# A decoder block on one core: the scan's input in a PSUM bank, and the sums over states on GpSimd

### What does this kernel compute?

```python
BC = x @ W_in + b_in
Bm, Cm = (BC[..., :N], BC[..., N:])                  # N = 16 states
dt = softplus((x @ W_dt1 + b_dt1) @ W_dt2 + b_dt2)
tmp = A * dt[..., None]
A_bar = jnp.exp(tmp)
B_barX = jnp.expm1(tmp) / tmp * dt[..., None] * Bm[:, :, None, :] * x[..., None]
def combine(e1, e2):
    a1, b1 = e1
    a2, b2 = e2
    return (a1 * a2, a2 * b1 + b2)
_, h = jax.lax.associative_scan(combine, (A_bar, B_barX), axis=1)
return jnp.sum(h * Cm[:, :, None, :], axis=-1) + D * x
```

### What was edited?

`bbar` is no longer written to one of two SBUF buffers but to one PSUM bank (`psB`), and the scan reads it there; with one bank, the next `bbar` waits for the scan before it. The bank is the one that `psY` had: the four matmuls per batch are gone, and GpSimd adds the fours in an SBUF tile, `ysum`, with three more additions per batch.

```diff
-U_LAG, PAIR_LAG, Y_LAG = -1.3, 2.5, 4.3
+U_LAG, PAIR_LAG = -1.3, 2.5
...
-        if n % 4 == 3:
-            add(1, t + Y_LAG, "pe", "y", n // 4)
...
-        bbar = sb("bbar", [128, 2, L])
+        ysum = sb("ysum", [128, L])
...
                         if i % 2 == 0:
-                            wait_earlier(pool, y_mm, p, i // 2, N // 4, 1)
+                            wait_earlier(pool, quad_done, p, i // 2, N // 4, 1)
                         pool.tensor_tensor(hpair[:, i % 2, :], hc[:, 2 * i % 4, :], hc[:, (2 * i + 1) % 4, :],
                                            ALU.add).then_inc(pair_done, 1)
-                        if i % 2:
+                        if i == 1:
+                            wait_earlier(pool, s1_done, p, 0, 1, 1)
                             pool.wait_ge(pair_done, nth(p, i, N // 2))
-                            pool.tensor_tensor(hpair[:, 0, :], hpair[:, 0, :], hpair[:, 1, :], ALU.add).then_inc(quad_done, 1)
+                            pool.tensor_tensor(ysum[:, :], hpair[:, 0, :], hpair[:, 1, :], ALU.add).then_inc(quad_done, 1)
+                        elif i % 2:
+                            pool.wait_ge(pair_done, nth(p, i, N // 2))
+                            pool.tensor_tensor(hpair[:, 0, :], hpair[:, 0, :], hpair[:, 1, :], ALU.add).then_inc(sum_done, 1)
+                            pool.wait_ge(sum_done, nth(p, i // 2 - 1, N // 4 - 1))
+                            pool.wait_ge(quad_done, nth(p, i // 2 - 1, N // 4))
+                            pool.tensor_tensor(ysum[:, :], ysum[:, :], hpair[:, 0, :], ALU.add).then_inc(quad_done, 1)
...
                     elif t == "bbar":
+                        wait_earlier(dve, h_done, p, i, N, 1)
                         dve.wait_ge(u_done, nth(p, i, N))
                         dve.wait_ge(a_done, nth(p, i, N))
-                        nc.vector.scalar_tensor_tensor(out=bbar[:, i % 2, :], in0=abar[:, i % N_ABAR, :], scalar=-1.0, in1=ub[:, i % 4, :],
+                        nc.vector.scalar_tensor_tensor(out=psB[:, :], in0=abar[:, i % N_ABAR, :], scalar=-1.0, in1=ub[:, i % 4, :],
                                                        op0=ALU.add, op1=ALU.mult).then_inc(bb_done, 1)
                     elif t == "scan":
                         dve.wait_ge(bb_done, nth(p, i, N))
-                        nc.vector.tensor_tensor_scan(hst[:, i % 2, :], abar[:, i % N_ABAR, :], bbar[:, i % 2, :], 0.0,
+                        nc.vector.tensor_tensor_scan(hst[:, i % 2, :], abar[:, i % N_ABAR, :], psB[:, :], 0.0,
                                                      ALU.mult, ALU.add).then_inc(h_done, 1)
...
-                        dve.wait_ge(y_mm, nth(p, N // 4 - 1, N // 4))
-                        nc.vector.scalar_tensor_tensor(out=lnin[0][:, :], in0=xcur[:, :], scalar=onepD[:, :], in1=psY[:, :],
+                        dve.wait_ge(quad_done, nth(p, N // 4 - 1, N // 4))
+                        nc.vector.scalar_tensor_tensor(out=lnin[0][:, :], in0=xcur[:, :], scalar=onepD[:, :], in1=ysum[:, :],
...
-                    elif t == "y":
-                        if isinstance(p, int) and p == 0 and i == 0:
+                    elif t == "centre":
+                        pe.wait_ge((s1_done, s2_done, s3_done)[i], nth(batch))
+                        if i == 0 and isinstance(batch, int) and batch == 0:
                             pe.wait_ge(w1_loaded, 16)
                             pe.wait_ge(consts_set, 3)
-                        pe.wait_ge(quad_done, nth(p, i, N // 4))
-                        if i == 0:
-                            wait_earlier(pe, s1_done, p, 0, 1, 1)
-                        mm(psY[:, :], ident, hpair[:, 0, :], start=(i == 0), stop=(i == N // 4 - 1)).then_inc(y_mm, 1)
-                    elif t == "centre":
-                        pe.wait_ge((s1_done, s2_done, s3_done)[i], nth(batch))
```

More of the change, by code:

```diff
@@ L263, in ps @@
             return ctx.enter_context(nc.psum_tensor(name, [128, 512], F32))
-        psY, psS0, psS1, psS2, psH0, psG, psU, psM = [ps(n) for n in ("psY", "psS0", "psS1", "psS2", "psH0", "psG", "psU", "psM")]
+        psB, psS0, psS1, psS2, psH0, psG, psU, psM = [ps(n) for n in ("psB", "psS0", "psS1", "psS2", "psH0", "psG", "psU", "psM")]
         psS, psH = [psS0, psS1, psS2], [psH0, psU]
@@ L291, in decoder_block @@
         bc_stored = [sem(f"bc_stored{q}") for q in range(B)]
-        cur_done, s1_done, pair_done, quad_done, y_mm = sems("cur_done s1_done pair_done quad_done y_mm")
+        cur_done, s1_done, pair_done, quad_done, sum_done = sems("cur_done s1_done pair_done quad_done sum_done")
         bc_landed = [sem(f"bc_landed{k}") for k in range(N_BC)]
```

### What did one profiled run look like?

One profiled execution on the slowest core, in us unless ns is written; L12 is line 12 of the kernel. 1 busy time (PEld: TensorE's weight loads), 2 busy tenths in 40 slices (PEclk: granted clock), 3 DMA queues, 4 the chain that ended last, 5 costly groups with the idle time before them and its releaser, 6 DMA issues.

```text
span 576.3 us, 4046 instructions
## 1 busy us (share of the span) xinstructions
PE 332.0 (58%) x960; PEld 130.7 (23%) x960; DVE 380.0 (66%) x586; ACT 202.7 (35%) x322; POOL 230.2 (40%) x159
## 2 busy tenths in 40 slices
PE   5420245105756855386666751956938718987785
PEld 0000001002312312243222220422313304432331
DVE  4799992908988766397989482898996415711222
ACT  3640042400225366021353572032533620465423
POOL 3486761801867644023496252063674100110000
PEclk9665575555588887596997966698879866999679
DMA  7643035230320623120211713022200110000000
GB/s 219 286 155 124 22 107 223 59 114 42 117 74 1 234 102 127 47 73 3 108 58 36 291 48 132 2 75 73 75 18 29 36 78 0 3 20 0 0 1 18
DMA packets 10561, 46.53 MB, mean 81 GB/s; under 512 B 2768, under 2 KB 4752, under 8 KB 6032
## 3 DMA queue, kind: packets, MB, share of 16 engines
q1 hardware_dynamic: 10544, 46.34, 21.7%
HBM read 42.76 MB, written 3.38 MB: 80 GB/s over the span
## 4 chain that ended last, share of the span: by engine, by line
PE 28%; DVE 25%; issue 23%; DMA 9%; POOL 8%; ACT 5%; SPq 1%; DVEq 1%; POOLq 0%; ACTq 0%
DVE hst L635 12%; DMA qs<-q_parts 6%; DVE bbar L630 5%; PE psM L902 5%; PE psU L889 4%; PE psS L831 3%; DVE hc L643 3%; POOL hpair L442 2%; PE psH L871 2%; DVE mx L685 2%; PE psU L871 2%; POOL ub L436 2%; PE psG L899 2%; POOL hpair L446 1%; PE psY L792 1%
## 5 line engine op out<-in xcount | busy, mean ns | idle before, releaser
L442 POOL TENSOR_TENSOR hpair<-hc 128x512 f32<-128x512 f32 x32 | 47.0, 1469 | 173.1 <-DVE hc L643 173.1
L436 POOL TENSOR_TENSOR ub<-bcb,xcur 128x512 f32<-128x512 f32 x64 | 99.7, 1574 | 39.1 <-DVE xcur L625 28.2
L635 DVE TENSOR_TENSOR_SCAN hst<-abar,bbar 128x512 f32<-128x512 f32 x64 | 109.2, 1706 | 0.2
L685 DVE TENSOR_REDUCE mx<-psS 128x3 f32<-128x462 f32 (+1 forms) x96 | 53.2, 580 | 62.8 <-PE psS L831 61.5
L831 PE MATMUL psS<-ks,qs 72*128 72x154 bf16 x256 | 39.9, 287 | 91.7 <-issue 39.8
L630 DVE SCALAR_TENSOR_TENSOR bbar<-abar,ub 128x512 f32<-128x512 f32 x64 | 84.6, 1322 | 8.1 <-ACT abar L504 5.9
L533 ACT ACTIVATE pt<-psS 128x512 f32<-128x512 f32 x80 | 47.6, 595 | 82.8 <-PE psS L860 45.0
L792 PE MATMUL psY<-hpair,W 128*128 128x512 f32 x32 | 26.2, 913 | 73.7 <-POOL hpair L446 73.7
L643 DVE SCALAR_TENSOR_TENSOR hc<-hst,rA,bcb 128x512 f32<-128x512 f32 x64 | 58.5, 914 | 0.1
L831 PEld LDWEIGHTS psS<-ks,qs 72*128 72x128 bf16 x256 | 24.9, 118 | 134.0 <-issue 89.3
L563 ACT ACTIVATE gl<-psU,W 128x512 f32<-128x512 f32 x32 | 22.0, 686 | 91.1 <-PE psU L889 90.9
(11 more groups left out here) (133 smaller groups left out, 440.4 us busy)
## 6 DMA issues: line engine op xcount, KB each, us to landing
bcb<-bc_rows SPq DMA_DIRECT2D x32, 1024.0 KB, 4.9
qs<-q_parts SPq DMA_DIRECT2D x12, 384.0 KB
q_parts<-qp SPq DMA_DIRECT2D x12, 128.0 KB, 1.7
ks<-k_parts SPq DMA_DIRECT2D x4, 360.0 KB
W<-in_pack SPq DMA_DIRECT2D x1, 1417.5 KB, 10.0
out_T<-dtall SPq DMA_DIRECT2D x4, 256.0 KB, 2.0
xall<-in_xT SPq DMA_DIRECT2D x1, 768.0 KB, 6.9
k_parts<-kpall SPq DMA_DIRECT2D x4, 120.0 KB, 2.0
```

The costliest lines, as they stand in the source:

```text
L436: pool.tensor_tensor(ub[:, i % 4, :], bcb[:, k % N_BC, r, :], xcur[:, :], ALU.mult).then_inc(u_done, 1)
L442: pool.tensor_tensor(hpair[:, i % 2, :], hc[:, 2 * i % 4, :], hc[:, (2 * i + 1) % 4, :], ALU.add).then_inc(pair_done, 1)
L635: nc.vector.tensor_tensor_scan(hst[:, i % 2, :], abar[:, i % N_ABAR, :], bbar[:, i % 2, :], 0.0, ALU.mult, ALU.add).then_inc(h_done, 1)
L685: nc.vector.tensor_reduce(mx[:, tile, h0:h1], psS[i % 2][:, 0:(h1 - h0) * MC].rearrange("p (h m) -> p h m", m=MC), AX.X, ALU.max).then_inc ...
```

### How long did it take before?

| | |
|---|---|
| time, median of 3 (lowest to highest) | 579.14 us (577.32 to 580.5) |
| span of the profiled execution | 576.3 us |
| VectorE (DVE) busy | 380.0 us, 66% |
| TensorE (PE) busy | 332.0 us, 58% |
| GpSimd (POOL) busy | 230.2 us, 40% |
| ScalarE (ACT) busy | 202.7 us, 35% |
| chain that ended last, largest shares | PE 28%, DVE 25%, issue 23%, DMA 9%, POOL 8% |
| first and last scan start at | 21.4 us and 438.8 us |

### What did the forecast say?

VectorE was taken to bound the kernel during the scans, losing time to GpSimd. Gains of 4 us (first batch), 15 us (other three) and 2 us (other products), less under 1 us for added sums, gave 20 us less: 559 us, between 546 and 574.

### What happened to the run time?

The kernel now needs 3.9% less time.

| | before | after |
|---|---|---|
| time, median of 4 (lowest to highest) | 578.23 us (576.5 to 580.5) | 554.99 us (554.27 to 557.05) |
| span of the profiled execution | 576.3 us | 552.9 us |
| VectorE (DVE) busy | 380.0 us | 356.2 us |
| GpSimd (POOL) busy, operations | 230.2 us, 159 | 210.8 us, 171 |
| TensorE (PE) busy | 332.0 us | 316.7 us |

The ratio is 0.9607, with a 95% interval of 0.9574 to 0.9639: faster by 23 us.

A forecast was written before the change was run, and what follows sets the result against it.

The forecast's parts named there:

- The main mechanism: Scan on VectorE: with one of two inputs in PSUM it should run at 1.21 us beside GpSimd; mean before 1706 ns.
- the win: Scans and products: about 4 us in the first batch, 15 us in the other three, 2 us from other products' waits.
- the price: 12 more GpSimd sums, 15 us of work, but under 1 us in total on the kernel's time.
- its premise: VectorE beside GpSimd: the two exclude each other only when a VectorE operation reads two operands in SBUF.
- Half of the waiting comes back: First batch: 16 scans lose about 0.5 us each; half comes back, about 4 us, as part moves to the products.
- Five us per later batch, from the late sum of pairs: Other three batches: the late sum (7.20 against 1.26 us) holds up GpSimd's attention work; 5 us per batch, 15 us.
- The added sums: End of each batch: one GpSimd sum of 1.26 us replaces a matmul of 1.12 us, under 1 us in total.
- its strongest rival: GpSimd slows the scan whatever it reads; 15 us of added sums fall on VectorE's path, about 590 us; slower: 0.08.

### Why was the prediction right in its total, and wrong in its sizes?

The time came out 4 us below the 559 us that were forecast, and inside the range of 546 to 574 us. The main mechanism held: the scan that reads one input in PSUM no longer waits for GpSimd, and that alone is worth 38.1 us. Three terms of the sum were mis-sized, and their errors nearly cancelled: the win was 38 us and not 21 us, the price 16 us and not 1 us. That the total came so close is luck.

The forecast took its premise, that a VectorE operation with one input in PSUM and GpSimd do not hold each other up, from the mean of the gate product alone. The timeline of the kernel before shows it directly, VectorE's gate product beside two of GpSimd's sums, each as quick as the quickest of its line to within 0.01 us:

```profile
254.62 1.26 POOL L442 TENSOR_TENSOR hpair<-hc 128x512 f32<-128x512 f32 x1 [25.77 <-DVE hc L643]
...
255.55 0.68 DVE L750 TENSOR_TENSOR gl<-gl,psG 128x512 f32<-128x512 f32 x1
...
255.96 1.27 POOL L446 TENSOR_TENSOR hpair<-hpair 128x512 f32<-128x512 f32 x1
```

One reading behind the forecast was not right. It took 1.21 us for the time of a scan without GpSimd beside it, from the scan at 46.92 us of the kernel before. A sum of pairs began beside that scan at 47.08 us and took 2.11 us in place of 1.26 us: there it was GpSimd that waited. The size of 1.21 us holds all the same.

- **The main cause: the scan no longer waits for GpSimd.** The forecast was that a scan with one input in PSUM runs at 1.21 us beside GpSimd. All 64 take about that: their mean went from 1706 to 1209 ns, with 1221 ns at most, where one had taken 5455 ns. With the product put back into one SBUF buffer, and nothing else changed, the mean was 1743 ns and the kernel took 593.06 us; the bank alone is worth 38.1 us. With GpSimd's work for the scan cut to an eighth of its columns, the scan of the kernel before, both inputs in SBUF, fell to a mean of 1283 ns: the wait is GpSimd's doing, not the scan's own. The Trainium skill (SBUF — State Buffer, section "Who interferes with whom") states that a VectorE instruction with at most one SBUF input, outside the 2-port modes, does not contend with GpSimd, while one with two SBUF inputs contends with a GpSimd instruction that reads SBUF. By that rule the scan is freed and the two products around it are not, and the trace agrees, with scans of 1.20 to 1.22 us and products of 0.70 to 5.2 us in the same kernel.
- **"Half of the waiting comes back" failed.** The forecast let part of the scan's waiting move on to the two products, so that for the first batch it counted half of 8 us, 4 us. The batch became 11.5 us shorter, the price of the added sums included. The scan lost 9.6 us, and the product in front of it lost 3.4 us more, where it was thought to take waiting over; the product behind gained only 1.1 us. A reason that fits, but that no run isolates: GpSimd now works while the scan runs (a pair sum of 1.26 us beside a scan of 1.21 us), and that work no longer stands in the products' way. Over the whole kernel, with the same added sums and one buffer in SBUF or in PSUM, the bank took 34.1 us from the scan and 3.5 us, net, from the products: no waiting moved to the products on balance.
- **"Five us per later batch, from the late sum of pairs" failed.** It was read from one sum that took 7.20 us instead of 1.26 us, and counted three times, 15 us. The kernel before has only two such sums, of 7.20 and 6.06 us, in the second and third batch; in the fourth the longest took 2.06 us. The three later batches gained 3.5, 4.7 and 3.1 us. With the added sums kept and the product in one SBUF buffer, no GpSimd operation among the scans took over 2.49 us, and still these batches took 115.15, 124.91 and 124.81 us, longer than in the kernel before. What the bank is worth in them against that kernel, 7.8, 8.2 and 7.0 us, has the size of the scans' own waiting: the scans of those three batches had 24.4 us more busy time in SBUF than in the bank. What one such stall costs by itself stays open.
- **The added sums were under-priced.** The twelve added GpSimd sums were put at under 1 us, on the ground that at the end of a batch one sum of 1.26 us replaces a matmul of 1.12 us. That part held: `s1` waited 16.6 us in all before and 16.2 us after. But the twelve sums also hold up VectorE's products, which still read two SBUF operands. Without them the changed kernel took 543.15 us, 11.8 us less: 6.5 us of it were the products' busy time, 5.3 us the wait of `s1`. With the sums in place of the matmuls and the product still in two SBUF buffers, the kernel took 590.86 us, 13.8 us more than before. The forecast had this price, 15 us, only in its strongest rival, in which GpSimd slows the scan whatever the scan reads; that rival's 590 us is what the kernel took without the bank.

So the ledger, one part changed after the other, is about 14 us lost by the sums in place of the matmuls, 2 us by the single buffer (not resolved from zero), and 38 us won by the bank: 22 us net, where 23 us were measured on the two kernels directly. The forecast had 21 us won and 1 us lost. That TensorE, freed of 16 matmuls, brought the gain is ruled out: they are gone, too, in the kernels without the bank, which took 590.86 and 593.06 us.

What is open: whether the write of the product to PSUM does anything of its own, which no run separates from the scan's read; and where the kernel with the sums moved and two SBUF buffers loses what VectorE's busy time, 8.6 us of 13.8 us more, does not explain.

### What carries over to other kernels?

Where VectorE and GpSimd work side by side, compare the smallest and the largest time of one VectorE line. The excess over the smallest, summed, is a first estimate of what GpSimd costs it: for the scan 109.2 us less 64 times 1.20 us, 32 us, and moving one of its two inputs to PSUM took 31.8 us off. Price work that is added to GpSimd also by the VectorE lines that still read two SBUF operands, not by the end of the chain alone: twelve sums of 1.3 to 1.8 us cost 12 us here, over half of it in those lines. When a change has a part that wins and a part that loses, run each alone: here a place for the twelve sums that VectorE doesn't feel would be worth up to 12 us more (an estimate, from the run that leaves them out).

### What did the runs show of the hardware that was not expected?

An engine that waits for the other does not always get its turn after one operation. The timeline of all engines in the changed kernel, second batch, and then of VectorE alone in the kernel before, in the 7.20 us in which GpSimd's sum stood still:

```profile
132.55 1.14 POOL L460 TENSOR_TENSOR bcf<-bcf,nmp 8x512 f32<-8x512 f32 x1 [0.87 <-ACT nmp L529]
132.99 4.82 DVE L636 SCALAR_TENSOR_TENSOR psB<-abar,ub 128x512 f32<-128x512 f32 x1
133.66 1.25 POOL L434 TENSOR_TENSOR ub<-bcb,xcur 128x512 f32<-128x512 f32 x1
...
134.88 1.14 POOL L464 TENSOR_TENSOR nmp<-bcf,nmp 8x512 bf16<-8x512 f32 x1
136.00 2.92 POOL L434 TENSOR_TENSOR ub<-bcb,xcur 128x512 f32<-128x512 f32 x2
```
```profile
165.47 1.20 DVE L635 TENSOR_TENSOR_SCAN hst<-abar,bbar 128x512 f32<-128x512 f32 x1
166.60 0.65 DVE L630 SCALAR_TENSOR_TENSOR bbar<-abar,ub 128x512 f32<-128x512 f32 x1
167.18 0.73 DVE L643 SCALAR_TENSOR_TENSOR hc<-hst,rA,bcb 128x512 f32<-128x512 f32 x1
...
170.22 1.21 DVE L635 TENSOR_TENSOR_SCAN hst<-abar,bbar 128x512 f32<-128x512 f32 x1
```

VectorE's product, 0.70 us at its quickest, stood from 132.99 to 137.81 us while GpSimd went through one operation after the other, with no gap between them. In the kernel before it was the other way round: seven VectorE operations from 165.47 to 171.43 us, each begun before the last had ended, and GpSimd's sum, begun at 165.29 us, ended only after them, at 172.49 us. The Trainium skill (SBUF — State Buffer, section "Summary: rules for kernel authors") has the second one to issue block until the first finishes. Here the wait lasted through a whole string of the first engine's operations.

The scan with one input in PSUM is as fast as the quickest with both in SBUF: 1197 to 1221 ns with the bank, 1201 ns for the quickest in the kernel before.
